# Masking the level scores in VectorE's read of PSUM instead of with a TensorE mask and a ScalarE relu

**Profiler page.** One profiled execution on the slowest core, in us unless ns is written; L12 is line 12 of the kernel. 1 busy time (PEld: TensorE's weight loads), 2 busy tenths in 40 slices (PEclk: granted clock), 3 DMA queues, 4 the chain that ended last, 5 costly groups with the idle time before them and its releaser, 6 DMA issues.

```text
span 1514.9 us, 84988 instructions
## 1 busy us (share of the span) xinstructions
PE 1305.0 (86%) x35140; PEld 863.3 (57%) x35140; DVE 963.0 (64%) x3575; ACT 797.0 (53%) x2985; POOL 385.8 (25%) x772
## 2 busy tenths in 40 slices
PE   2699999998888999898898988789888988888884
PEld 1466566665555665565565665556655665555542
DVE  3644446776676766566776776677666677667543
ACT  1122335666665654466565665465555666556552
POOL 0001122233331322233321332233232233222230
PEclk9799679989997986789999998999787899989897
DMA  5000000000000000000000000000000000000000
GB/s 128 1 2 3 3 2 4 6 6 6 6 6 5 6 6 5 7 6 6 6 5 6 6 6 6 7 6 6 6 6 5 6 6 6 5 6 5 4 6 6
DMA packets 11288, 12.71 MB, mean 8 GB/s; under 512 B 2304, under 2 KB 10624, under 8 KB 10752
## 3 DMA queue, kind: packets, MB, share of 16 engines
q1 hardware_dynamic: 10880, 6.96, 2.1%
HBM read 4.86 MB, written 2.10 MB: 5 GB/s over the span
## 4 chain that ended last, share of the span: by engine, by line
PE 63%; ACT 12%; issue 11%; DVE 11%; SPq 1%; DMA 1%; POOL 0%; DVEq 0%; ACTq 0%; POOLq 0%
PE Z L288 15%; PE Z L297 7%; DVE HH L321 5%; PE RG L722 4%; PE RG L693 4%; PE RG L706 4%; ACT VE L546 4%; ACT SR L834 3%; PE FR L513 3%; PE OB L790 3%; ACT TH L303 3%; PE FR L539 2%; PE FR L624 2%; PE PB L412 2%; PE Z L417 2%
## 5 line engine op out<-in xcount | busy, mean ns | idle before, releaser
L321 DVE TENSOR_TENSOR_SCAN HH<-TH,EF 128x16 f32<-128x16 f32 (+1 forms) x1088 | 243.9, 224 | 410.6 <-ACT TH L303 401.8
L303 ACT ACTIVATE TH<-Z 128x8 f32<-128x8 f32 (+1 forms) x1088 | 193.8, 178 | 557.9 <-PE Z L288 550.9
L288 PEld LDWEIGHTS Z<-HH,W 128*32 128x32 f32 x16384 | 249.0, 116 | 398.9 <-DVE HH L321 272.4
L288 PE MATMUL Z<-HH,W 128*32 128x4 f32 x16384 | 344.3, 181 | 96.8 <-DVE HH L321 66.8
L310 DVE SCALAR_TENSOR_TENSOR EF<-HH,NH 128x16 f32<-128x16 f32 (+1 forms) x1088 | 240.5, 221 | 42.2 <-ACT NH L432 5.0
L834 ACT ACTIVATE SR<-SR,nmx 128x96 f32<-128x96 f32 (+2 forms) x512 | 146.7, 376 | 0.0
L344 POOL TENSOR_SCALAR sm<-sm 128x1 f32<-128x1 f32 x32 | 7.1, 222 | 526.0 <-DVE sm L339 526.0
L297 PE MATMUL Z<-zeros 128*128 128x256 bf16 x736 | 130.4, 294 | 0.3 <-issue 0.3
L722 PE MATMUL RG<-QG,KP 64*32 64x256 f32 x2560 | 110.9, 398 | 0.0
L693 PE MATMUL RG<-maskb,identb 128*128 128x256 bf16 x444 | 92.0, 291 | 8.2 <-ACT SR L818 2.6
L800 ACT ACTIVATE A<-RG 128x512 f32<-128x512 f32 x160 | 95.8, 599 | 4.8 <-PE RG L722 4.8
(11 more groups left out here) (181 smaller groups left out, 2241.6 us busy)
## 6 DMA issues: line engine op xcount, KB each, us to landing
X<-in_x SPq DMA_DIRECT2D x4, 512.0 KB, 11.0
out<-x SPq DMA_DIRECT2D x128, 16.0 KB, 1.5
W<-in_mats SPq DMA_DIRECT2D x1, 1856.0 KB, 10.3
C<-in_consts SPq DMA_DIRECT2D x1, 769.0 KB, 5.1
G<-in_gamma_rows SPq DMA_DIRECT2D x1, 64.0 KB, 9.1
COLS<-in_cols SPq DMA_DIRECT2D x1, 6.0 KB, 6.5
```

Source lines behind the costliest of these rows:

```text
L288: mm = nc.tensor.matmul(Z[p][m:m + 32, 8 * t + 4 * lay:8 * t + 4 * lay + 4], w[f"r{lay + 1}"][:, m:m + 32], prev[:, 4 * lay:4 * lay + 4], ...
L303: nc.scalar.activation(TH[t % 2][:, cols, 1], Z[p][:, 8 * t + cols.start:8 * t + cols.stop], ACT.Tanh, scale=-0.5).then_inc(S("th"), 1)
L321: v.tensor_tensor_scan(out=flat(HH[p][:, t + 1, cols, :]), data0=flat(TH[t % 2][:, cols, :]), data1=flat(EF[t % 2][:, cols, :]), initial=0 ...
```

**Starting point.**

| what | value |
| --- | --- |
| median of 3 runs | 1509.24 us (1507.15 to 1524.98) |
| profiled execution, its own time | 1517.0 us |
| its span in the trace | 1514.9 us |
| granted TensorE clock, mean over the span | 0.889 |
| TensorE matmuls busy | 1305.0 us (86%) |
| VectorE busy | 963.0 us (64%) |
| ScalarE busy | 797.0 us (53%) |
| GpSimd busy | 385.8 us (25%) |
| chain that ended last | TensorE 63%, ScalarE 12%, issue 11%, VectorE 11% |

**Task.**

```python
def _phi(x):
    return jax.nn.elu(x) + 1.0
...
    qp, kp = (_phi(q), _phi(k))
...
    out = jnp.einsum('bhcd,bhde->bhce', qc, s_kv) + jnp.einsum('bhcd,bhcde->bhce', qc, kv_scan)
    norm = jnp.sum(qc * s_k[:, :, None, :], axis=-1, keepdims=True) + jnp.sum(qc * jnp.cumsum(kc, axis=2), axis=-1, keepdims=True)
    out = out / jnp.maximum(norm, EPS)
...
    glob = chunked_causal_linear_attention(q, k, v, chunk=chunk_size)
    for lvl in range(num_levels):
        block = 2 ** (lvl + 1)
        k_lvl = causal_block_mean(k, block) @ haar_Wk[lvl].T
        v_lvl = causal_block_mean(v, block) @ haar_Wv[lvl].T
        glob = glob + scale_w[lvl] * chunked_causal_linear_attention(q, k_lvl, v_lvl, chunk=chunk_size)
```

**Modification.** VectorE gets a copy of the causal mask as 0 and 1 in SBUF. The two mask matmuls ahead of each level's scores are dropped (those of the local scores stay), the ScalarE relu from RG into A is dropped, and VectorE multiplies RG by the 0/1 mask into A. The multiplications are dealt to the same steps at which the relu stood (8, 10, 16, 20 and 24), ahead of the local minimum, the increments and the back transposes of the same step. The result is the same, since scores of the positive feature map are not negative.

```diff
@@ -41,18 +41,17 @@
      "pe_score4": 23, "pe_t2": 24, "pe_own3": 24, "pe_y2": 25, "pe_rows0": 25, "pe_lv0": 26, "pe_lv1": 26,
      "pe_lv2": 26, "pe_norm": 27, "pe_own4": 27, "pe_means0": 28, "pe_cand": 28, "pe_means1": 29, "pe_rows1": 30,
      "pe_pre": 31,
-     "act_cell": 1, "act_cell2": 1, "act_lc0": 2, "act_lc1": 4, "act_lc2": 6, "act_gate": 8, "act_m0": 8,
-     "act_val0": 9, "act_m1": 10, "act_val1": 11, "act_alpha": 12, "act_lx0": 12, "act_lx1": 13, "act_query": 14,
-     "act_relua": 14, "act_expa": 15, "act_m2": 16, "act_lx2": 17, "act_gx": 18, "act_t1": 18, "act_lx3": 19,
-     "act_m3": 20, "act_relub": 21, "act_loc0": 22, "act_expb": 22, "act_loc1": 23, "act_t2": 24, "act_m4": 24,
-     "act_rows0": 26, "act_norm": 27, "act_rows1": 27, "act_means0": 28, "act_cand0": 28, "act_cand1": 29,
-     "act_means1": 29, "act_cand2": 30, "act_rows2": 31,
+     "act_cell": 1, "act_cell2": 1, "act_lc0": 2, "act_lc1": 4, "act_lc2": 6, "act_gate": 8, "act_val0": 9,
+     "act_val1": 11, "act_alpha": 12, "act_lx0": 12, "act_lx1": 13, "act_query": 14, "act_relua": 14,
+     "act_expa": 15, "act_lx2": 17, "act_gx": 18, "act_t1": 18, "act_lx3": 19, "act_relub": 21, "act_loc0": 22,
+     "act_expb": 22, "act_loc1": 23, "act_t2": 24, "act_rows0": 26, "act_norm": 27, "act_rows1": 27,
+     "act_means0": 28, "act_cand0": 28, "act_cand1": 29, "act_means1": 29, "act_cand2": 30, "act_rows2": 31,
      "dve_sum": 0, "dve_turn": 1, "dve_diff": 2, "dve_nst": 2, "dve_cd": 3, "dve_cg": 3, "dve_gsum": 6, "dve_x1": 6,
-     "dve_nag": 7, "dve_lm0": 7, "dve_lm1": 8, "dve_silu": 9, "dve_ast": 9, "dve_nap": 9, "dve_aag": 12,
-     "dve_inc0": 12, "dve_mixg": 14, "dve_aap": 14, "dve_mix": 15, "dve_phia": 15, "dve_x3": 18, "dve_dst": 18,
-     "dve_x2": 19, "dve_bst": 19, "dve_dag": 20, "dve_lb0": 20, "dve_bag": 20, "dve_dap": 21, "dve_inc1": 21,
-     "dve_nrms": 22, "dve_lb1": 22, "dve_phib": 23, "dve_lb2": 24, "dve_x4": 25, "dve_bap": 27, "dve_w0": 27,
-     "dve_w1": 27, "dve_w2": 30, "dve_w3": 31,
+     "dve_nag": 7, "dve_lm0": 7, "dve_lm1": 8, "dve_m0": 8, "dve_silu": 9, "dve_ast": 9, "dve_nap": 9, "dve_m1": 10,
+     "dve_aag": 12, "dve_inc0": 12, "dve_mixg": 14, "dve_aap": 14, "dve_mix": 15, "dve_phia": 15, "dve_m2": 16,
+     "dve_x3": 18, "dve_dst": 18, "dve_x2": 19, "dve_bst": 19, "dve_dag": 20, "dve_lb0": 20, "dve_bag": 20,
+     "dve_m3": 20, "dve_dap": 21, "dve_inc1": 21, "dve_nrms": 22, "dve_lb1": 22, "dve_phib": 23, "dve_lb2": 24,
+     "dve_m4": 24, "dve_x4": 25, "dve_bap": 27, "dve_w0": 27, "dve_w1": 27, "dve_w2": 30, "dve_w3": 31,
      "pool_nroot": 2, "pool_nroot2": 2, "pool_aroot": 3, "pool_bo": 9, "pool_droot": 10, "pool_nres": 17,
      "pool_klx": 18, "pool_st": 20, "pool_broot": 23, "pool_qg": 26,
 }
@@ -61,7 +60,7 @@
         "g1T", "g2T", "oT", "tern", "go"] + [f"hk{l}" for l in range(4)] + [f"hv{l}" for l in range(4)]
 
 CONSTS = {"ident": 128, "means": LEVELS * 128, "hmask": HEADS, "bmask": BATCH, "gmask": HG,
-          "addmask": 3 * TC, "neghalf": 2, "ones": 128, "omask": HO, "zbias": 128, "onehot": 256, "bo": 128}
+          "addmask": 3 * TC, "causal": TC, "neghalf": 2, "ones": 128, "omask": HO, "zbias": 128, "onehot": 256, "bo": 128}
 
 
 def build(nc, ins, out):
@@ -714,14 +713,13 @@
                 pe.wait_ge(S("qg"), c + 1)
                 pe.wait_ge(S("phi_b"), c + 1)
             take(pe, c, cc, "s", l)
-            add_mask(0)
             at = 128 * l + 128
             for b in range(BATCH):
                 for j in range(2):
                     rows = slice(64 * j, 64 * j + 64)
                     m = nc.tensor.matmul(RG[TC * b:TC * b + TC, j, 0:HO * TC],
                                          KP[p][rows, at + TC * b:at + TC * b + TC],
-                                         QG[p][rows, b, :, :].rearrange("p h t -> p (h t)"), start=False, stop=True,
+                                         QG[p][rows, b, :, :].rearrange("p h t -> p (h t)"), start=True, stop=True,
                                          skip_group_check=True)
             m.then_inc(S("ring_mm"), 1)
 
@@ -793,12 +791,13 @@
             if BATCH - 1 in bs:
                 m.then_inc(S("past"), 1)
 
-        def level_relu(act, c, cc, l):
-            ring_ready(act, c, cc, "s", l)
+        def level_masked(v, c, cc, l):
+            ring_ready(v, c, cc, "s", l)
             if cc >= 1 or l >= 2:
-                act.wait_ge(S("av"), 5 * c + l - 1)
-            nc.scalar.activation(A[l % 2][:].rearrange("p (j h) t -> p j h t", j=2), halves_of_ring(), ACT.Relu)\
-                .then_inc(S("ring_read"), 1)
+                v.wait_ge(S("av"), 5 * c + l - 1)
+            v.tensor_tensor(A[l % 2][:].rearrange("p (j h) t -> p j h t", j=2), halves_of_ring(),
+                            c_["causal"].rearrange("p (j h t) -> p j h t", j=1, h=1).broadcast_to([128, 2, HO, TC]),
+                            ALU.mult).then_inc(S("ring_read"), 1)
 
         def own_tensor(pe, c, cc, k, l):
 
@@ -1135,9 +1134,6 @@
                         for r in range(blocks_of(cc)):
                             if t == AT[f"act_lc{r}"]:
                                 local_copy(act, c, cc, r)
-                        for l in range(LEVELS):
-                            if t == AT[f"act_m{l}"]:
-                                level_relu(act, c, cc, l)
                     if proj:
                         for n in range(2):
                             if t == AT[f"act_val{n}"]:
@@ -1258,6 +1254,9 @@
                         if t == AT["dve_phib"]:
                             features(v, q, kp, False)
                     if attn:
+                        for l in range(LEVELS):
+                            if t == AT[f"dve_m{l}"]:
+                                level_masked(v, c, cc, l)
                         for n in range(2):
                             if t == AT[f"dve_lm{n}"]:
                                 local_min(v, c, cc, n)
@@ -1370,7 +1369,7 @@
     consts = np.concatenate([np.eye(128), means.reshape(128, -1),
                              np.repeat(np.eye(HEADS), DH, axis=0), np.repeat(np.eye(BATCH), TC, axis=0),
                              np.tile(np.repeat(np.eye(HG), DH, axis=0), (HG, 1)),
-                             np.tile(add, (BATCH, 1)), np.full((128, 2), -0.5), np.ones((128, 128)),
+                             np.tile(add, (BATCH, 1)), np.tile((s <= t).astype(np.float32), (BATCH, 1)), np.full((128, 2), -0.5), np.ones((128, 128)),
                              np.tile(np.repeat(np.eye(HO), DH, axis=0), (2, 1)), zbias, onehot,
                              np.broadcast_to(a[B_ + "bo"][None], (128, D))],
                             axis=1).astype(np.float32)
```

**Estimate beforehand.** No one engine was taken to bound the kernel; waits pass from TensorE to ScalarE to VectorE. Added VectorE work of 1.4 less 0.3 us relief, 1.1 us a turn over 32 chunks, gave 1544 us, range 1508 to 1572.

**After the run.** The kernel now needs 2.9% more time.

| what | before | after |
| --- | --- | --- |
| median | 1508.36 us (4 runs, 1507.15 to 1524.98) | 1558.15 us (4 runs, 1549.55 to 1561.12) |
| ratio after to before | | 1.0294, 95% interval 1.0212 to 1.0377 |
| profiled execution, its own time; span | 1517.0 us; 1514.9 us | 1557.03 us; 1555.2 us |
| granted TensorE clock, mean | 0.889 | 0.853 |

The kernel became 2.9% slower, by the medians some 50 us. All ratios here leave out the runs that were over 1.5% longer than the fastest of the same kernel, so a ratio is not always the quotient of the medians beside it.

What follows compares the result with a forecast made beforehand.

Steps and rivals of the forecast that it cites:

- The sum, +35 us: Whole kernel: 1.4 - 0.3 = 1.1 us a turn over 32 chunks, about +35 us, slower at about 1544 us.
- The size of a multiplication: Each of VectorE's five new operations a turn: 512 columns at 1.11 ns a column, estimated at 0.70 us.
- Steps 20 and 24 add their whole length, 1.4 us.: VectorE's multiplications there precede a 0.7 us transpose already delaying the next scan step, so they add 1.4 us a turn.
- Those of steps 8, 10 and 16 fall mostly into waits.: VectorE's multiplications at these steps fall mostly into the time in which it waits for the scan's tanh.
- TensorE's relief, 0.3 us a turn.: Five mask pairs leave TensorE, three on the chain, at most 1.05 us a turn; 0.3 us of it counted.
- The relu that leaves ScalarE counts nothing.: The relu dropped from ScalarE stands in gaps, so nothing was counted for it.

**Why the prediction was right in its direction and too low in its size.**

It said 1544 us with a range of 1508 to 1572; 1558.15 us was measured, 1.0294 times the time before (1.0212 to 1.0377). The direction and the range held. The sum, +35 us, fell short of +50. Two of its terms were wrong, both towards too short a time, and a third was a little too large. Steps below are those of the recurrent scan, 32 to a turn, each timed from the start of VectorE's scan instruction to the start of the next, in the mean over 24 turns; a turn treats one chunk.

- **The main cause, VectorE's added work.** With the multiplications on VectorE and the masks still added by TensorE the kernel already took 1.029 (1.0237 to 1.0344) times the time before, the ratio of the whole change; against runs of the kernel before at a like clock (0.891 to 0.897) it is an estimated 1.021. Without it, with the masks dropped and the relu left on ScalarE, no loss was measured (0.9973, 0.9925 to 1.0021). So the added work makes the kernel slower, and dropping the masks on top of it gained nothing that shows. The work tells at three steps: 8, 20 and 24 are each 0.53 to 0.64 us longer, in the changed kernel and in that one; masking only levels 3 and 4 on VectorE made steps 20 and 24 longer by 0.59 and 0.60 us. The same instruction at step 16, with nothing long behind it, cost nothing: with the masks kept that step took 1.09 us, as before.
- **The size of a multiplication** was estimated at 0.70 us from the increments' multiply; it took 0.69. The Trainium skill, "VectorE: DVE Perf Modes", section "The TRN2 errata", gives (N+151)/0.96 ns for an fp32 tensor_tensor add, 691 ns at 512. The trace agrees: 692 ns in the median, here for a multiply with one operand in PSUM.
- **Steps 20 and 24 add their whole length, 1.4 us.** They added 0.57 + 0.58 = 1.15 us, a little less than foreseen. That the transpose behind the multiplication already delayed the scan held at step 24 but not at step 20: there, in the turn from 850 us on, the transpose of before ended at 868.75 us and the tanh at 868.76, so the transpose just filled the gap and the multiplication overfilled it.
- **Those of steps 8, 10 and 16 fall mostly into waits.** This step of the prediction failed for step 8. It stands ahead of the second local minimum, 0.95 us, that already filled the step, and the step grew from 1.41 to 1.93 us in the mean, of which steps 9 to 11 gave back 0.11. It was the very pattern that the prediction named for steps 20 and 24, and it was there to be read in the timeline of before. Step 10 grew by 0.16 us and step 16 not at all, as forecast.
- **TensorE's relief, 0.3 us a turn.** This term failed because it left out the clock. The relief alone (no mask at all, relu left on ScalarE) measured 0.9973 (0.9925 to 1.0021), nothing that can be told from zero, at granted clocks of 0.872 to 0.897 against 0.892 to 0.915 before. The relief itself is there: two of those runs, at 0.891 and 0.897, took 1488.88 and 1482.90 us, where the kernel before took 1512.69 at 0.891 and 1503.77 at 0.896, and with two pairs of matmuls of zeros put back at steps 7 and 9 the same kernel measured 0.9886 (0.982 to 0.9952). In the changed kernel the relief shows as 0.25 us at steps 14 to 19, and against it steps 12 and 13 lost 0.70 us to the lower clock. Over 32 chunks that is an estimated 0.70 x 32 = 22 us, more than the 14 us by which the prediction was short.
- **Where the clock fell, and what held it.** In the 6 us up to the start of step 11 of a turn of the changed kernel TensorE was busy 4.35 us, with waits of 0.2 to 0.7 us for VectorE, and in the next 6 us the granted clock was 0.50, the lower of its two levels (1.2 of 2.4 GHz). With the masks kept, or with zeros at steps 7 and 9, the steps of the first two mask pairs, it stayed at 1.00 in that stretch. With the masks kept TensorE waited for VectorE there too (0.26 to 0.37 us at a time), and was busy 5.15 of 6 us. The Trainium skill, "TensorE: Matmul & The Clock Gate", section "HAM oscillation", describes matmuls that wait for a DMA in each pass of a loop, and each time start again at the lower clock. The trace agrees only in part: the fall comes behind waits and in most turns, but the waits here are for VectorE, and in the turn shown none is longer than 0.7 us.
- **The relu that leaves ScalarE counts nothing.** No run isolated it.

What stays open: how the loss of the whole change divides between VectorE's order and the clock. At a like clock the added VectorE work costs an estimated 32 us (the four runs with the masks kept against the mean of 1507.5 us of the kernel before) and the dropped masks give back an estimated 22 us (two runs without the mask, 1485.9 us in the mean, against the same). That leaves some 10 of the 50 us, so by this estimate the other 40 go with the lower clock of the changed kernel, 0.853 to 0.860. This is not shown: no run of the kernel before was granted so little, and the waits for VectorE can themselves be what brings the lower clock. Zeros at steps 7 and 9 mended steps 12 and 13 of the changed kernel, yet it took 1.0313 (1.0235 to 1.039) times the time before, since the lower clock then came more often at the turn's end. Why it moved there was not settled. Other places for the multiplications, behind the transposes or the minimum, were not tried, so that their place and not VectorE's load alone is to blame is read from the steps, and not shown by a run.

**What to carry to other kernels.**

Ask of each added instruction what stands behind it in its engine's own order within the same gap: 0.69 us ahead of a 0.7 or 0.95 us instruction was nearly all lost, and in an empty gap it cost nothing. Work taken off TensorE was a gain here only where the granted clock held: 320 matmuls less gained nothing that could be told from zero, and 1.1% when a few matmuls of zeros stood in its waits. So look at both the steps and the granted clock before a unit's busy time is counted as saved.

**What the runs showed of the hardware.**

- The time of one kernel follows its granted clock closely from run to run: the kernel before took 1486.56 us at 0.913 and 1520.82 us at 0.882 in one series of 25 runs, and 1501.27 us at 0.900 and 1515.23 us at 0.886 in one of seven.
- The mask pairs, two matmuls of 256 bf16 columns, kept the clock of the steps that follow: at steps 11 and 12 the groups of 16 recurrent matmuls were slow (over 0.36 us) in 38 of 48 cases in the changed kernel, in 2 before, in none when the changed kernel kept the masks, and in 2 when it got zeros at steps 7 and 9.
- While GpSimd runs its key expansion and state update, VectorE's scan instruction is longer than the usual 0.19 us: at steps 24 and 25 it takes 0.58 and 0.62 us in the median before, and 0.58 and 1.07 us after.
